# Feed-forward last part: normalisation on ScalarE, its modulation on VectorE over two tiles at once, three pipeline stages, rounds written out

## What was changed

ScalarE now does the normalisation of each tile as one activation, total * rstd + shifted, with rstd and shifted = -mean * rstd from VectorE. VectorE multiplies both tiles by the gain in one operation of 256 columns and adds the biased residual in another. The work on a pair spreads over three rounds: expert sums of n; total, mean and variance of n-1; reciprocal, normalisation and output of n-2. `total_y` has two buffers, `biased` three. All rounds are written out. In the part ahead, two pairs of semaphores are merged into one each, with the same order of waits (not shown).

```diff
@@ -1771,9 +1772,9 @@
             HALF_E = E // 2
             base, acc, y = sb3("fc_base", [P, 2, 2, D]), sb3("fc_acc", [P, 2, 2, D]), sb3("fc_y", [P, 2, 2, D])
             part_e, part_2, part_1 = sb3("fc_part_e", [P, 2, 2, HALF_E, D]), sb3("fc_part_2", [P, 2, 2, D]), sb3("fc_part_1", [P, 2, 2, D])
-            biased, scaled, total_y = sb3("fc_biased", [P, 2, 2, D]), sb3("fc_scaled", [P, 2, D]), sb3("fc_total", [P, 2, D])
+            biased, scaled, total_y = sb3("fc_biased", [P, 3, 2, D]), sb3("fc_scaled", [P, 2, D]), sb3("fc_total", [P, 2, 2, D])
             stats, mv = sb3("fc_stats", [P, 2, 6]), sb3("fc_mean_var", [P, 2, 2])
-            std, rstd = sb3("fc_std", [P, 2]), sb3("fc_rstd", [P, 2])
+            std, rstd, shifted = sb3("fc_std", [P, 2]), sb3("fc_rstd", [P, 2]), sb3("fc_shifted", [P, 2])
             e_ps = part.enter_context(nc.psum_tensor("fc_e_ps", [P, 4, 2, 512], F32))
 
             def sig(name):
@@ -1783,32 +1784,24 @@
             e_done, added, scaled_done = sig("e_done"), sig("added"), sig("scaled_done")
             base_done, part_done, biased_done, total_done = sig("base_done"), sig("part_done"), sig("biased_done"), sig("total_done")
             mv_done, std_done, y_done = sig("mv_done"), sig("std_done"), sig("y_done")
+            rstd_done, normed_done = sig("rstd_done"), sig("normed_done")
             dve_steps, pool_steps = s.sem("fc_dve_steps"), s.sem("fc_pool_steps")
-
-            def rounds(eng, body):
-                def with_stages(i, b):
-                    body(i, b, [x for x, ahead in zip("EN", (0, -1)) if in_range(i, b + ahead, RING3)])
-
-                all_rounds(eng, RING3, with_stages, 1)
 
             with nc.Block() as block:
 
                 @block.sync
                 def _(sp):
-                    def body(i, b, stages):
-                        n = i * RING3 + b
-                        if in_range(i, b + 3, RING3):
-
+                    load_pair(sp, 2, 2)
+                    for n in range(PAIRS + 2):
+                        if exists(n + 3) and exists(n):
                             added.wait(sp, n)
                             base_done.wait(sp, n)
                             biased_done.wait(sp, n)
-                            load_pair(sp, n + 3, (b + 3) % RING3)
-                        if "N" in stages:
-                            y_done.wait(sp, n)
+                            load_pair(sp, n + 3, (n + 3) % RING3)
+                        if exists(n - 2):
+                            y_done.wait(sp, n - 1)
                             for t in range(2):
-                                y_stored[(b - 1) % 2].mark(sp.dma_start(out_t[(n - 1) * 2 + t], y[:, (b - 1) % 2, t, :]), 16)
-
-                    rounds(sp, body)
+                                y_stored[n % 2].mark(sp.dma_start(out_t[(n - 2) * 2 + t], y[:, n % 2, t, :]), 16)
                     for k in range(2):
                         y_stored[k].wait(sp, PAIRS // 2 * 32)
 
@@ -1816,124 +1809,123 @@
                 def _(pool):
                     steps = Steps(pool, pool_steps)
 
-                    def body(i, b, stages):
-                        n = i * RING3 + b
-                        steps.start(pairs_done(n))
-                        if "E" in stages:
-                            k = b % 2
-                            ins_done[b].wait(pool, 64 * i + 64)
-                            added.wait(pool, n - 1)
-                            base_done.mark(pool.tensor_tensor(base[:, k], y1[:, b], bias[:, bass.ds(n * 2, 2), :], ALU.add))
-                            y_done.wait(pool, n - 1)
-                            biased_done.mark(pool.tensor_tensor(biased[:, k], xin[:, b], two(consts[:, 3, :]), ALU.add))
-                            scaled_done.wait(pool, n + 1)
-                            part_done.wait(pool, n)
-                            part_at = steps.mark(pool.tensor_tensor(part_2[:, :, :, :], part_e[:, k, :, 0:2], part_e[:, k, :, 2:4], ALU.add))
-                            steps.wait(part_at)
-                            total_done.wait(pool, n - 1)
-                            part_done.mark(pool.tensor_tensor(part_1[:, k], part_2[:, :, 0], part_2[:, :, 1], ALU.add))
-
-                    rounds(pool, body)
+                    for n in range(PAIRS):
+                        k, slot = n % 2, n % RING3
+                        ins_done[slot].wait(pool, 64 * (n // RING3) + 64)
+                        added.wait(pool, n - 1)
+                        base_done.mark(pool.tensor_tensor(base[:, k], y1[:, slot], bias[:, n * 2:n * 2 + 2, :], ALU.add))
+                        y_done.wait(pool, n - 2)
+                        biased_done.mark(pool.tensor_tensor(biased[:, n % 3], xin[:, slot], two(consts[:, 3, :]), ALU.add))
+                        scaled_done.wait(pool, n + 1)
+                        part_done.wait(pool, n)
+                        steps.wait(steps.mark(pool.tensor_tensor(part_2[:, :, :, :], part_e[:, k, :, 0:2], part_e[:, k, :, 2:4], ALU.add)))
+                        total_done.wait(pool, n - 1)
+                        part_done.mark(pool.tensor_tensor(part_1[:, k], part_2[:, :, 0], part_2[:, :, 1], ALU.add))
 
                 @block.scalar
                 def _(act):
-                    def body(i, b, stages):
-                        n = i * RING3 + b
-                        if "E" in stages:
-                            k = b % 2
+                    for n in range(PAIRS + 2):
+                        if exists(n):
+                            k = n % 2
                             part_done.wait(act, n - 1)
                             for t in range(2):
                                 e_done.wait(act, 2 * n + t + 1)
                                 for e in range(HALF_E, E):
                                     last = act.activation(part_e[:, k, t, e - HALF_E, :], e_ps[:, 2 * k + t, 1, (e - HALF_E) * D:(e - HALF_E) * D + D],
-                                                          ACT.Copy, scale=coef[:, bass.ds(n * 2 + t, 1), e])
+                                                          ACT.Copy, scale=coef[:, n * 2 + t:n * 2 + t + 1, e])
                             scaled_done.mark(last)
-                        if "N" in stages:
+                        if exists(n - 2):
+                            rstd_done.wait(act, n - 1)
+                            for t in range(2):
+                                last = act.activation(scaled[:, t, :], total_y[:, n % 2, t, :], ACT.Identity, bias=shifted[:, t:t + 1],
+                                                      scale=rstd[:, t:t + 1])
+                            normed_done.mark(last)
+                        if exists(n - 1):
                             mv_done.wait(act, n)
                             std_done.mark(act.activation(std[:, :], mv[:, :, 1], ACT.Sqrt, bias=eps[:, 0:1]))
 
-                    rounds(act, body)
-
                 @block.tensor
                 def _(pe):
-                    def body(i, b, stages):
-                        n = i * RING3 + b
-                        if "E" in stages:
-                            ins_done[b].wait(pe, 64 * i + 64)
-
-                            scaled_done.wait(pe, n - 1)
-                            added.wait(pe, n - 1)
-                            for t in range(2):
-                                for k in range(2):
-                                    last = pe.matmul(e_ps[:, 2 * (b % 2) + t, k, :], y1T[:, b, t, :],
-                                                     w12[:, HALF_E * k:HALF_E * k + HALF_E, :].rearrange("p e d -> p (e d)"),
-                                                     start=True, stop=True)
-                                e_done.mark(last)
-
-                    rounds(pe, body)
+                    for n in range(PAIRS):
+                        slot = n % RING3
+                        ins_done[slot].wait(pe, 64 * (n // RING3) + 64)
+                        scaled_done.wait(pe, n - 1)
+                        added.wait(pe, n - 1)
+                        for t in range(2):
+                            for k in range(2):
+                                last = pe.matmul(e_ps[:, 2 * (n % 2) + t, k, :], y1T[:, slot, t, :],
+                                                 w12[:, HALF_E * k:HALF_E * k + HALF_E, :].rearrange("p e d -> p (e d)"),
+                                                 start=True, stop=True)
+                            e_done.mark(last)
 
                 @block.vector
                 def _(dve):
                     steps = Steps(dve, dve_steps)
-                    SUM, NORM = HALF_E - 1, 3
-
-                    def body(i, b, stages):
-                        n = i * RING3 + b
-                        steps.start(pairs_done(n) * SUM + pairs_done(n - 1) * NORM)
-                        k, before = b % 2, (b - 1) % 2
+
+                    def add_expert(n, e, had):
+                        k = n % 2
+                        if e == 0:
```

(138 more changed lines are left out.)

## The program it belongs to

```python
h = jnp.einsum('ecd,edf->ecf', disp, w1) + b1[:, None, :]
y = (jnp.einsum('ecf,efd->ecd', h, w2) + b2[:, None, :]).reshape(E * cap, D)
out = jnp.where(keep[:, None], gate_val[:, None] * y[jnp.minimum(slot, E * cap - 1)], 0.0)
...
y2 = _ln(y1 + _moe(y1, wg, w1, b1, w2, b2), ln2_g, ln2_b)
...
x = x + gb * y2        # the kernel folds gb into the gain and bias rows of _ln
```

## The kernel as it stood

| | |
|---|---|
| time, median of 3 runs | 3110.68 us (3109.91 to 3114.71) |
| the profiled execution | 3111.22 us, span 3109.4 us |
| busy over the span | PE 87%, PEld 77%, DVE 73%, ACT 46%, POOL 27% |
| last part, 3010 to 3050 us, busy per 10 us | PE 7.3, DVE 9.3 to 9.6, ACT 4.8, POOL 7.1; granted clock 1.00 |
| VectorE's first operation of the last part, and its last | 2943.14, 3105.75 us |
| total, 128x256 add in SBUF (L1906), mean | 630 ns |
| ScalarE normalisation of one 128x128 tile in the part ahead (L1418), mean | 489 ns |
| ScalarE table load in the last part (L1853) | 1, of 1283 ns |

### Its profile

The page is one execution under the profiler, slowest core; times in us unless marked ns, Lnnn a source line. Parts: engine busy times, 40 slices in busy tenths (PEclk is TensorE's granted clock), DMA queues, the critical chain, the costliest instruction groups (busy, mean ns, idle before and its releaser), DMA issues. The chain is left out here.

```text
span 3109.4 us, 96649 instructions
## 1 busy us (share of the span) xinstructions
PE 2705.8 (87%) x40820; PEld 2383.2 (77%) x40820; DVE 2260.7 (73%) x5021; ACT 1415.9 (46%) x3164; POOL 839.5 (27%) x1084
## 2 busy tenths in 40 slices
PE   4777787389999999999999999999999997678776
PEld 3555555389999999999999999998999986567522
DVE  4999999476777677767776777667776773566499
ACT  2555555044444454445444544444444443455344
POOL 2444444011121112111211112111211121566276
PEclk8999999699999999999999999999999999788899
DMA  2011110300000000000000000000000000311133
GB/s 61 29 30 30 30 30 24 71 4 8 11 9 7 7 9 11 7 7 8 12 8 7 7 13 7 7 7 13 8 7 7 11 6 17 104 58 54 41 102 89
DMA packets 106000, 76.19 MB, mean 25 GB/s; under 512 B 10096, under 2 KB 102896, under 8 KB 105456
## 3 DMA queue, kind: packets, MB, share of 16 engines
q1 hardware_dynamic: 105584, 70.14, 8.0%
HBM read 48.15 MB, written 21.95 MB: 23 GB/s over the span
## 5 line engine op out<-in xcount | busy, mean ns | idle before, releaser
L1164 DVE TENSOR_TENSOR l_v<-l_ring,l_ks 64x512 f32<-64x512 f32 x1024 | 706.1, 690 | 452.0 <-PE l_ring L1026 438.3
L946 ACT ACTIVATE l_qa<-l_ring 64x512 f32<-64x512 f32 x1024 | 638.1, 623 | 619.3 <-PE l_ring L1026 610.3
L1024 PE MATMUL l_ring<-l_hT_hi,l_w_hi 128*128 128x256 f32 x3072 | 896.4, 292 | 19.4 <-DVE l_v L1164 10.4
L1026 PE MATMUL l_ring<-l_hT_hi,l_w_lo 128*128 128x256 f32 x3072 | 859.5, 280 | 0.0
L1025 PE MATMUL l_ring<-l_hT_lo,l_w_hi 128*128 128x256 f32 x3072 | 859.4, 280 | 0.0
L916 POOL TENSOR_TENSOR l_qa<-l_qa,l_rden 128x384 f32<-128x384 f32 (+1 forms) x320 | 279.2, 884 | 1327.7 <-DVE l_rden L1176 939.6
L1024 PEld LDWEIGHTS l_ring<-l_hT_hi,l_w_hi 128*128 128x128 f32 x3072 | 577.8, 188 | 58.5 <-DVE l_qa L1178 20.5
L1025 PEld LDWEIGHTS l_ring<-l_hT_lo,l_w_hi 128*128 128x128 f32 x3072 | 579.2, 189 | 0.2 <-issue 0.2
L1026 PEld LDWEIGHTS l_ring<-l_hT_hi,l_w_lo 128*128 128x128 f32 x3072 | 578.9, 188 | 0.0
L1069 PE MATMUL l_o_ps<-l_qa,l_wo 64*128 64x128 f32 x8192 | 491.3, 272 | 2.4 <-DVE l_qa L1178 2.4
L1069 PEld LDWEIGHTS l_o_ps<-l_qa,l_wo 64*128 64x128 f32 x8192 | 467.4, 185 | 19.0 <-issue 2.5
(11 more groups left out here) (224 smaller groups left out, 3156.5 us busy)
## 6 DMA issues: line engine op xcount, KB each, us to landing
l_staged<-L_wqkv SPq DMA_DIRECT2D x32, 192.0 KB, 2.8
l_x<-x SPq DMA_DIRECT2D x64, 64.0 KB
x<-l_y SPq DMA_DIRECT2D x64, 64.0 KB
l_h<-x SPq DMA_DIRECT2D x64, 64.0 KB
l_xres<-x SPq DMA_DIRECT2D x64, 64.0 KB
l_wo<-L_wo SPq DMA_DIRECT2D x2, 2048.0 KB, 17.9
x<-l_xres SPq DMA_DIRECT2D x64, 64.0 KB
fa_x<-x SPq DMA_DIRECT2D x64, 64.0 KB, 2.3
```

Of the source, the lines that this page charges most:

```text
L946: last = act.activation(qa[half(ab), :, heads_of(u, par), :].rearrange("p t c s -> p c t s"), ps, ACT.Relu, scale=SCALE)
L1024: pe.matmul(ps[:, c], w_hi[:, cols], hi, start=True, stop=False)
L1026: last = pe.matmul(ps[:, c], w_lo[:, cols], hi, start=False, stop=True)
L1164: last = dve.tensor_tensor(v[half(ab), :, heads_of(u, par), :].rearrange("p t c s -> p c t s"), ps, scale, ALU.mult)
```

## Expected

VectorE was taken to bound the last 163 us; -8.4 us (replaced operations), -3.3 (written-out rounds) and +2 (drain) gave -9.7 us, so 3101 us, range 3094 to 3107.

## Measured

The kernel needs nearly the same time, 0.43% less.

The changed kernel took 3096.39 us, the median of 5 runs (3094.66 to 3101.19), beside 3112.8 us for the kernel before: a ratio of 0.9957, with a 95% interval of 0.9944 to 0.9969. The span of the profiled execution fell from 3109.4 to 3095.4 us. From VectorE's first operation of the last part to the end of its last one, it is 148.83 us (2943.50 to 3092.33) instead of 163.22, so 14.4 us came from there. The interval of the ratio stands for 10 to 17 us, so it holds these 14.4 us as well as the 16.4 us between the medians.

A forecast was written before the change was run, and what follows sets the result against it.

The forecast's parts named there:

- writing out the rounds: Last part: writing out the 24 looped rounds saves 0.14 us each, 3.3 us.
- VectorE's round is the limit: Last 163 us: VectorE, busy 95% of the time, sets the pace; TensorE, ScalarE and GpSimd have slack.
- ScalarE has room for the norm: Last part: the normalisation moves to ScalarE, about 1.0 us a round, which its slack takes.
- The feared reloading of ScalarE's table: ScalarE, last part: 1.28 us reloads twice a round, about 6.0 us a round, some 3140 us; chance of slower 0.04.
- the price of the modulation: VectorE round: first 256-column op, about 0.51 us including its wait, plus about 0.15 for overlapping GpSimd's base sum.
- VectorE's round waits for nobody: Last part: VectorE's round, 5.02 us looped and 4.88 written out, waits for no other engine.
- the 1.72 us of the replaced operations: Removed from each VectorE round: subtract-and-gain, reciprocal, the wait for it and last multiply-add, 1.72 us start to start.
- The other three that came in: New in VectorE's round: reciprocal with its wait (0.24 us), two-column op (about 0.15), second 256-column op (0.40).
- the replaced block: VectorE round: 1.72 us becomes 1.30, less 0.15 given back; 0.27 saved a round, 8.4 us over 31 rounds.
- the drain: Kernel's end: third stage adds one chain of reciprocal, ScalarE norm, modulation and sum, about 2 us that nothing hides.

## Review

### Why the time fell by 14 us, and where the prediction was right and wrong

**The main cause.** VectorE sets the pace in the last part, and its round became 4.52 us instead of 5.02. The last part shrank by 14.4 us: 3.9 by writing out the rounds, and 10.5 by a shorter VectorE round, about half of that its own work and half less waiting for GpSimd. In a round GpSimd makes the base sum (y1 plus the experts' bias), the bias operation (x plus the bias row) and, in two steps, the sum of the parts (ScalarE's four scaled experts). The waiting does not show as idle time: a VectorE operation with two inputs in SBUF is recorded as longer when it starts during one of them (the total, 0.65 us instead of 0.41).

- Written out: with the rounds of the kernel before written out and nothing else, the last part took 159.36 us instead of 163.22, and a round 4.89 us.
- Own work: take away what GpSimd holds up, and a round goes from 4.22 to 4.03 us. The 4.22 is worked out, not run: 4.89 less 0.24 (a total of 0.65 us where 0.41 is its time alone) and 0.43 (the old subtract-and-gain, 0.95 us to the next start beside GpSimd and 0.52 alone). The 0.24 is borne out by a run: with two useless operations ahead of the total it was free, and the round took 4.92 us, as 4.22, 0.43 and the 0.27 of their place make. The 4.03 is measured: the changed kernel without GpSimd's base sum has rounds of 4.02 to 4.03.
- Held up by GpSimd: 0.67 us a round before (0.24 and 0.43), 0.49 after. The total (the 256-column add of both halves) escapes, and the modulation (the multiplication by the gain) is held a little longer than the old subtract-and-gain was.

Over 29 rounds, 0.37 us each, that is 10.8 us; filling and draining the third stage cost 0.2.

The 0.43 rests on two rows of the kernel before: a subtract-and-gain that started at 3097.42, 0.11 us after GpSimd's base sum (the first line), and took 0.95 us to the next start, and the last but one, when no base sum was left to run:

```profile
3097.31 0.72 POOL L1826 TENSOR_TENSOR fc_base<-fc_y,f_bias 128x256 f32<-128x256 f32 x1
...
3102.30 0.60 DVE L1921 SCALAR_TENSOR_TENSOR fc_scaled<-fc_total,fc_mean_var,f_mods 128x128 f32<-128x128 f32 x2
3102.82 0.15 DVE L1925 RECIPROCAL fc_rstd<-fc_std 128x2 f32<-128x2 f32 x1
```

**Right: VectorE's round is the limit, and ScalarE has room for the norm.** In a stretch of 10 us VectorE was busy 98% of the time, ScalarE rose from 4.8 to 7.2 us, and nothing in the steady rounds waits for the norm: it takes 0.88 us from 3044.08 and is done 1.4 us ahead of the modulation. The feared reloading of ScalarE's table did not come: one load of 1283 ns in the last part, before and after.

**Right: writing out the rounds.** 0.14 us in 24 rounds, 3.3 us, was forecast from one written-out round; 3.9 us was measured.

**Wrong: the price of the modulation, and that VectorE's round waits for nobody.** The modulation was put at 0.51 us and about 0.15 for meeting GpSimd's base sum. It takes 0.95 to the next start. The base sum starts 0.09 us ahead of it (3046.28 and 3046.37), and the modulation ends only 0.27 us after it. With the base sum taken away, the same operation took 0.42 us, and the kernel 3084.27 us. The old subtract-and-gain had been held in the same place, but only the first of its two tiles. The forecast read the 1.72 us of the replaced operations as work, though 0.43 of it was such a wait. The other three that came in were each put a little too dear, 0.65 us measured for 0.79 forecast, so that the replaced block fell from 1.72 to 1.60 us, not to 1.45.

**Not foreseen: the total.** It was taken as unchanged, and it fell from 0.65 us, in all rounds but the first and the last when the kernel before is written out, to 0.42 us. The reason is its place: before, it started 0.36 us after GpSimd's bias operation, while that ran. Now reciprocal and shift, 0.31 us together, stand ahead of it, and it starts 0.67 us after, just ahead of GpSimd's next operation. Two useless operations in that place, in the written-out kernel before, made the total 0.41 us as well, and cost 0.03 us a round instead of 0.27. With the total first and GpSimd's bias operation taken away, it took 0.41 us too. The trace of the kernel before already held this: in some rounds of its loop VectorE came 0.23 us late, the total started 0.68 us after the bias operation, and took 0.41 us.

```profile
3044.48 0.73 POOL L1828 TENSOR_TENSOR fc_biased<-fc_x,f_mods 128x256 f32<-128x256 f32 x1 [1.40 <-DVE fc_y L1932]
...
3045.16 0.41 DVE L1906 TENSOR_TENSOR fc_total<-fc_acc,fc_part 128x256 f32<-128x256 f32 x1
```

**Mis-sized: filling and draining.** About 2 us was forecast for the drain. From the last pair's first sum to the end it is 8.52 us instead of 7.22, so 1.3. But the second round, that of the second pair, has no output to finish yet and takes 3.59 us instead of 4.67. Net, 0.2 us.

Altogether 9.7 us were forecast, and the last part gave 14.4. That the time came into the range is partly luck: of the 0.37 us a round, the replaced block gave 0.12 where 0.27 was forecast, and the total gave 0.24 where nothing was; the drain, too dear by 1.8 us, left the sum on the cautious side.

**How fragile it is.** In the changed kernel with the total put ahead of the reciprocal, the two-column shift met GpSimd's sum of the parts, took 1.27 us instead of 0.19, and the kernel took 3119.67 us, slower than before the change. With the shift then made from two operations that read one tensor and one value per partition each, it was 3097.72 us: the total was held up again, but the modulation less. What counts in this half of the gain is therefore the sum of all that GpSimd holds up in a round, and no single order. The rounds add up that way: 4.03 us without the base sum, 0.24 for the total and 1.07 for the shift make 5.34 us, and 5.33 was measured in the run of 3119.67 us.

**The rule.** The Trainium skill, "SBUF — State Buffer", section "Who interferes with whom", says that a VectorE instruction with two SBUF inputs contends with a GpSimd instruction that reads SBUF; its section "Summary: rules for kernel authors" adds that the second one to issue is blocked until the first is finished. The traces agree in the main: 2 columns behind a sum of 1.26 us took 1.27 us, while operations with one tensor and a per-partition scalar took 0.21 us in the same place. Only the end differs: by the recorded times the one that waits is let in 0.1 to 0.15 us before the other ends (see the last section). It works in the other direction as well: GpSimd's sum of the parts takes 1.53 us when the total starts 0.02 us ahead of it, and 1.27 us in the kernel without the base sum, where it starts just after the total has ended.

### What to carry to other kernels

Before pricing a VectorE operation that reads two SBUF tensors, look at what GpSimd runs at its start: the mean in the profile mixes held and free instances, so read the least, the median and the most, and take the wait out of what you remove as well as putting it into what you add. In a loop of fixed order, moving such an operation by a few tenths of a microsecond can be worth more than shortening it: here the total's new place gave 0.24 us a round, VectorE's own work 0.19. A further pipeline stage costs its drain, but gave back most of it here in the second round, 1.1 us of 1.3.

### What the runs showed of the hardware

A VectorE operation of two columns took 1.27 us behind a GpSimd operation of 1.26 us, and 0.16 us when free: its size says little when it stands there. By the recorded times GpSimd lets go before its end: the total, alone 0.41 us, started 0.36 us after a bias operation of 0.72 and took 0.65, so it could run from about 0.60 us on. This is an estimate from these rows; the modulation gives 0.58 (started 0.09 us after a base sum of 0.73, took 0.91, alone 0.42). And the total of the changed kernel, which in the steady rounds starts 0.67 us after the bias operation and 0.02 us ahead of GpSimd's next one, took 0.41 to 0.43 us in all 32 rounds.
